# Running half of the tokens ahead from the end of attention into the second feed-forward

## The edit

Two spare buffers (`OB = 2`) hold the outputs of the last two pairs. Pairs 6 and 7 are no longer projected into feature rows: `project_rows` uses the attention output as the stationary operand, 128 tokens at a time, and adds into a PSUM bank of token rows, into which `turn_rows` has first turned the sum of pairs 0 to 5. Half A goes through all of this, the norms and the turning of `z` before half B; the order of the norms changes with it. The first expert of the second feed-forward (`HEAD = FC = 4` chunks) runs as 4 units of 256 columns for half A and 4 for half B; the other 28 chunks stay as they were. The transposes that filled TensorE's wait are gone here: `IDLE_TURNS` loses its third entry, and `END_TURNS` is defined and not used. The low part of half A's hidden activations moves from VectorE to GpSimd. Cut to its core:

```diff
+    OB = 2
...
+    psR = [psY[:, 0:HS].rearrange("p (j e) -> p j e", e=E), psT[:]]
+    psR = [rows[:, 0:HALF] for rows in psR]
...
-    IDLE_TURNS = [(26, 4, 4), (22, 3, 7), (45, 2, 7)]
+    IDLE_TURNS = [(26, 4, 4), (22, 3, 7)]
+    END_TURNS = (6, 6)
+    HEAD = FC
+    Z_TURN = 2
...
+    def unit_half(g):
+        return (g - NC) // HEAD if NC <= g < NC + 2 * HEAD else None
+    def unit_cols(g):
+        return slice(0, S) if unit_half(g) is None else cols[unit_half(g)]
+    def room_of(g):
+        return slice(0, S) if unit_half(g) is None else slice(0, HS)
+    def chunk_of(g):
+        return g if g < NC + HEAD else g - HEAD
...
+        for norm in (("y", 0, 0), ("z", 2, 0), ("y", 0, 1), ("z", 2, 1)):
             norm_scale(norm)
+        for n in range(HEAD):
+            low_h(NC + n)
         feed_forward(1)
...
+        def second_feed_forward():
+            output_stats(0)
+            scale_output(0)
+            output(0)
+            dve.wait_ge(x2_done, 1)
+            norm_stats(("z", 2, 0), lambda j: x_a[:, j])
+            norm_z(("z", 2, 0), lambda j: x_a[:, j])
+            low_last_o(1)
+            low_z(2, 0)
+            output_stats(1)
+            scale_output(1)
+            hidden(NC)
+            output(1)
+            dve.wait_ge(x2_done, 2)
+            norm_stats(("z", 2, 1), lambda j: x_a[:, j])
+            hidden(NC + 1)
+            norm_z(("z", 2, 1), lambda j: x_a[:, j])
+            hidden(NC + 2)
+            low_z(2, 1)
+            for n in range(3, NC + HEAD + 1):
+                if n < NC + HEAD:
+                    hidden(NC + n)
+                if n > HEAD:
+                    low_h(NC + n - 1)
+            back_to_x(1, x_a, x_b)
...
+        def attention_end():
+            reciprocals(SLOTS - 1)
+            low_o(LAST - 1)
+            mix(SLOTS - 1)
+            copy_p(SLOTS - 3)
             nc.vector.scalar_tensor_tensor(x_a[:], beta_b[:].to_broadcast([P, J, E]), ATTN_SCALE, x_b[:],
                                            ALU.mult, ALU.add).then_inc(residual_done, 1)
             low_last_o(0)
-            low_last_o(1)
...
+        def second_feed_forward():
+            high_z(2, 0)
+            for n in range(NC + HEAD + 1):
+                if n < NC + HEAD:
+                    gates(NC + n)
+                if n == 2:
+                    high_z(2, 1)
+                if n >= 1:
+                    high_h(NC + n - 1)
+                if n >= 2 * HEAD and (due := split_due(1, n - HEAD)) is not None:
+                    split_high(*due)
+            act.wait_ge(d_done, 2 * NC + HEAD)
+            turn_copies()
...
+        def attention_end():
+            act.wait_ge(wo_done, LAST - 1)
+            nc.scalar.activation(turn_T[:], psY[:], ACT.Identity, bias=bo_s[:]).then_inc(y_T_done, 1)
+            copy_p(SLOTS - COPY)
+            copy_p(SLOTS - COPY + 1)
             nc.scalar.activation(act_warm[:], ident[:, 0:1], ACT.Silu)
+            high_last_o(0)
+            copy_p(SLOTS - 2)
+            copy_p(SLOTS - 1)
+            high_last_o(1)
...
+        def second_feed_forward():
+            pe.wait_ge(z_hi_done, HALVES * 2 + 1)
+            pe.wait_ge(w_split, lo_count(NE) - 1)
+            for n in range(NC + HEAD + DOWN):
+                g = NC + n
+                if n == HEAD:
+                    pe.wait_ge(z_hi_done, HALVES * 3)
+                if n < NC + HEAD:
+                    if n >= 2 * HEAD and chunk_of(g) % FC == 0:
+                        pe.wait_ge(w_split, lo_count(chunk_of(g) // FC) - 1)
+                    gate_up(g, (z_lo_done, HALVES * 2 + n // HEAD + 1) if n in (0, HEAD) else None)
+                if n >= DOWN:
+                    down(g - DOWN)
+                if n == Z_TURN:
+                    transpose_half(2, 1)
+            for half in range(HALVES):
+                pe.wait_ge(dT_copied, HALVES + half + 1)
+                turn_back(half).then_inc(dT_back, 1)
...
-        def project_last(half):
-            if half == 1:
+        def turn_rows(half):
+            if half == 0:
                 pe.wait_ge(y_T_done, 1)
-            pe.wait_ge(o_lo_done, LAST + half + 1)
-            three_pass(nc, psY[:, cols[half]], wo_hi[:, LAST], wo_lo[:, LAST], o_hi[:, cols[half]], o_lo[:, cols[half]],
-                       False, True, same_group=half == 1).then_inc(wo_done, 1)
+            else:
+                wait_copied(SPARE_T)
+            for n in range(HALF):
+                at = half * HS + n * P
+                nc.tensor.matmul(psR[half][:, n], turn_T[:, at:at + P], ident[:], start=n == 0, stop=False, skip_group_check=True)
+        def project_rows(g, half):
+            pe.wait_ge(o_lo_done, g + (half + 1 if g == LAST else 1))
+            for n in range(HALF):
+                at = slice(half * HS + n * P, half * HS + (n + 1) * P)
+                hi, lo = o_hi[:, g % OB, at], o_lo[:, g % OB, at]
+                nc.tensor.matmul(psR[half][:, n], hi, wo_hi[:, g], start=False, stop=False, skip_group_check=True)
+                nc.tensor.matmul(psR[half][:, n], hi, wo_lo[:, g], start=False, stop=False, skip_group_check=True)
+                last = nc.tensor.matmul(psR[half][:, n], lo, wo_hi[:, g], start=False, stop=g == LAST, skip_group_check=True)
+            if g == LAST:
+                last.then_inc(rows_done, 1)
...
+        def attention_end():
+            transpose_p(SPARE_T)
+            transpose_p(SPARE_T + 1)
+            weigh_last(0)
+            turn_rows(0)
+            project_rows(LAST - 1, 0)
+            project_rows(LAST, 0)
+            transpose_p(SPARE_T + 2)
+            transpose_p(SPARE_T + 3)
+            turn_rows(1)
+            weigh_last(1)
+            project_rows(LAST - 1, 1)
+            transpose_half(2, 0)
+            project_rows(LAST, 1)
...
```

More of the change, by code:

```diff
@@ L125, in program @@
     raw_o = room[:, QK + V:QK + V + O].rearrange("p (g e) -> p g e", e=E)
-    o_hi, o_lo = m.sb("o_hi", [P, S], F32R), m.sb("o_lo", [P, S], F32R)
+    OB = 2
+    o_hi, o_lo = m.sb("o_hi", [P, OB, S], F32R), m.sb("o_lo", [P, OB, S], F32R)
     gate, hid = e1[:, 0:2], e1[:, 2:4]
@@ L151, in program @@
     g_done, u_done, d_done = m.sem("g_done"), m.sem("u_done"), m.sem("d_done")
-    gate_done, hid_done, h_hi_done, h_lo_done = m.sem("gate_done"), m.sem("hid_done"), m.sem("h_hi_done"), m.sem("h_lo_done")
+    gate_done, hid_done, h_hi_done, h_lo_done, h_lo_pool = (
+        m.sem(n) for n in ("gate_done", "hid_done", "h_hi_done", "h_lo_done", "h_lo_pool"))
     dT_copied, dT_back, x_done = m.sem("dT_copied"), m.sem("dT_back"), m.sem("x_done")
@@ L160, in program @@
     pv_done, o_hi_done, o_lo_done, wo_done = m.sem("pv_done"), m.sem("o_hi_done"), m.sem("o_lo_done"), m.sem("wo_done")
-    y_T_done, y_turned, y_scaled, residual_done, x2_done = (
-        m.sem(n) for n in ("y_T_done", "y_turned", "y_scaled", "residual_done", "x2_done"))
-    NORMS = [("z", 0, 0), ("z", 0, 1), ("z", 1, 0), ("z", 1, 1), ("y", 0, 0), ("y", 0, 1), ("z", 2, 0), ("z", 2, 1)]
+    y_T_done, rows_done, y_scaled, residual_done, x2_done = (
+        m.sem(n) for n in ("y_T_done", "rows_done", "y_scaled", "residual_done", "x2_done"))
+    NORMS = [("z", 0, 0), ("z", 0, 1), ("z", 1, 0), ("z", 1, 1), ("y", 0, 0), ("z", 2, 0), ("y", 0, 1), ("z", 2, 1)]
     X_v, out_v = X[0].rearrange("(p j) e -> p j e", j=J), out[0].rearrange("(p j) e -> p j e", j=J)
@@ L189, in program, with low_ready, units @@
     DOWN = 4
-    IDLE_TURNS = [(26, 4, 4), (22, 3, 7), (45, 2, 7)]
+    IDLE_TURNS = [(26, 4, 4), (22, 3, 7)]
[10 more added lines that the diff above has]
+        return g if g < NC + HEAD else g - HEAD
+    def low_ready(g):
+        if NC <= g < NC + HEAD:
+            return h_lo_pool, g - NC + 1
+        return h_lo_done, g + 1 - (HEAD if g >= NC + HEAD else 0)
+    def units(chunks):
+        return chunks if chunks <= NC else chunks + HEAD
     def chunk(w, g):
-        return w[:, g // FC % RING, g % FC * P:(g % FC + 1) * P]
+        c = chunk_of(g)
+        return w[:, c // FC % RING, c % FC * P:(c % FC + 1) * P]
     def split_due(f, c):
@@ L271, in turned_at @@
     def turned_at(i):
-        return [s for s in range(SLOTS) if min(s + TURN, TURNED_LAST) == i]
+        return [i - TURN] if i >= TURN else []
     def copied_at(i):
-        return [s for s in range(SLOTS) if min(s + COPY, COPIED_LAST) == i]
+        return [i - COPY] if i >= COPY else []
     def pair_due(i, lags):
@@ L290, in bank_t @@
         return psT[:]
-    def half_due(i, lag):
-        return HALF_AT.index(i - lag) if i - lag in HALF_AT else None
     SCALED_V, SCALED_LESS, MIXED_V = (0, 2), (2,), (3,)
-    COPIED_V = (SLOTS - 3, SLOTS - 1)
+    COPIED_V = (SLOTS - 3,)
     def scaled_by_vector(i):
@@ L430, in mix, with low_h @@
                 nc.gpsimd.tensor_tensor(e1[:, i % E1], e1[:, i % E1], e2[:, i % E2], ALU.add).then_inc(probs_pool, 1)
+        def low_h(g):
+            at = room_of(g)
+            pool.wait_ge(h_hi_done, g + 1)
```

(143 more changed lines are left out.)

5 lines of the change are left out of this document (removed).

## What the kernel has to compute

```python
x = x + 0.5 * ffn(layernorm(x))
x = x + attention(layernorm(x))
x = x + 0.5 * ffn(layernorm(x))          # the same weights as the first
# x: 512 tokens x 128 features per core

def ffn(x):                               # 8 experts, all of them for every token, summed
    return sum((silu(x @ Wg[e]) * (x @ Wu[e])) @ Wd[e] for e in range(8))     # hidden 512 each

def attention(x):                         # 16 heads of 64; q1, q2, k1, k2 of 64 each
    P = softmax(q1 k1^T / 8) - lam * softmax(q2 k2^T / 8)
    y = concat(P @ v) @ Wo + bo           # Wo: 1024 x 128
    return layernorm(y) * gamma * 0.2 + beta * 0.2
```

## Baseline

| what | value |
|---|---|
| median of the runs | 335.43 us (335.09 to 349.78, 3 runs) |
| profiled execution, its own time | 335.48 us |
| its span (slowest core, core 4) | 333.3 us, granted clock 0.998 |
| spans of the 8 cores | 332.0 to 333.3 us |
| PE (TensorE matmul) busy | 319.3 us, 96% |
| DVE (VectorE) busy | 262.1 us, 79% |
| ACT (ScalarE) busy | 259.1 us, 78% |
| POOL (GpSimd) busy | 218.8 us, 66% |
| chain that ended last | PE 82%, DVE 11%, ACT 3% |
| idle transposes (L803) between attention and second feed-forward | 54 in the stretch from 254.9 to 262.7 us |

### One profiled run, no edit

The page is one execution under the profiler, slowest core; times in us unless marked ns, Lnnn a source line. Parts: engine busy times, 40 slices in busy tenths (PEclk is TensorE's granted clock), DMA queues, the critical chain, the costliest instruction groups (busy, mean ns, idle before and its releaser), DMA issues.

```text
span 333.3 us, 5208 instructions; the slowest of 8 cores (332.0 to 333.3 us)
## 1 busy us (share of the span) xinstructions
PE 319.3 (96%) x1652; PEld 216.0 (65%) x1652; DVE 262.1 (79%) x496; ACT 259.1 (78%) x566; POOL 218.8 (66%) x203
## 2 busy tenths in 40 slices
PE   8999999999898999999999999999898999999996
PEld 8688788887455554555554555554467788888884
DVE  3876789886889898899988888988896676666663
ACT  2878888884689987999989899898854377777762
POOL 2535677993199796999998898879952135555510
PEclk9999999999999999999999999999999999999999
DMA  6486756430000030000300000000000003332000
GB/s 158 154 219 126 213 141 156 115 94 3 0 2 2 0 94 3 0 0 2 84 15 0 0 2 1 3 0 0 2 0 4 0 0 84 104 95 96 3 0 31
DMA packets 21532, 16.73 MB, mean 50 GB/s; under 512 B 3289, under 2 KB 17410, under 8 KB 21506
## 3 DMA queue, kind: packets, MB, share of 16 engines
q1 hardware_dynamic: 21506, 16.41, 18.5%
HBM read 16.14 MB, written 0.26 MB: 49 GB/s over the span
## 4 chain that ended last, share of the span: by engine, by line
PE 82%; DVE 11%; ACT 3%; POOL 1%; issue 1%; DVEq 0%; POOLq 0%; ACTq 0%
PE psA L896 13%; PE psA L35 9%; PE psO L922 8%; PE psA L36 8%; PE psA L39 8%; PE psT L913 8%; PE psY L35 5%; PE psY L39 5%; PE psY L36 5%; DVE neg_max L550 3%; PE psM L35 3%; PE psT L803 2%; DVE e L557 2%; PE psM L39 2%; PE psM L36 2%; DVE k_lo L540 1%
## 5 line engine op out<-in xcount | busy, mean ns | idle before, releaser
L550 DVE TENSOR_REDUCE neg_max<-psA 128x1 f32<-128x512 f32 x128 | 82.0, 682 | 10.5 <-PE psA L896 10.0
L739 ACT ACTIVATE e<-psA,neg_max 128x512 f32<-128x512 f32 x128 | 87.2, 695 | 3.1 <-DVE neg_max L550 2.5
L512 DVE TENSOR_TENSOR e<-psA,e 128x512 f32<-128x512 f32 x64 | 44.2, 691 | 36.1 <-ACT e L695 26.4
L430 POOL TENSOR_TENSOR e<-e 128x512 f32<-128x512 f32 x48 | 63.2, 1316 | 5.6
L695 ACT ACTIVATE e<-psA 128x512 f32<-128x512 f32 x64 | 38.3, 599 | 24.6 <-PE psA L39 22.7
L424 POOL TENSOR_SCALAR e<-e,recips 128x512 f32<-128x512 f32 x48 | 42.2, 879 | 18.6 <-DVE recips L554 18.5
L746 ACT ACTIVATE room<-psT 128x512 f32<-128x512 f32 x60 | 36.6, 610 | 9.2 <-PE psT L913 9.0
L402 POOL TENSOR_TENSOR wd_lo<-raw_d,wd_hi 128x512 fp32r<-128x512 f32 x15 | 20.9, 1394 | 31.9 <-ACT wd_hi L680 31.9
L913 PE MATMUL psT<-ident,e 128*128 128x128 f32 x240 | 39.3, 286 | 0.1
L913 PEld LDWEIGHTS psT<-ident,e 128*128 128x128 f32 x240 | 25.2, 140 | 21.9 <-issue 20.1
L402 POOL TENSOR_TENSOR wg_lo<-raw_g,wg_hi 128x512 fp32r<-128x512 f32 x15 | 21.9, 1460 | 20.7 <-ACT wg_hi L680 20.7
(11 more groups left out here) (178 smaller groups left out, 724.1 us busy)
## 6 DMA issues: line engine op xcount, KB each, us to landing
raw_g<-in_L_ffn_Wg_dram SPq DMA_DIRECT2D x16, 256.0 KB, 3.1
raw_u<-in_L_ffn_Wu_dram SPq DMA_DIRECT2D x16, 256.0 KB, 3.7
raw_d<-in_L_ffn_Wd_dram SPq DMA_DIRECT2D x16, 256.0 KB, 4.8
room<-in_L_attn_Wq_dram SPq DMA_DIRECT2D x4, 256.0 KB, 7.7
room<-in_L_attn_Wk_dram SPq DMA_DIRECT2D x4, 256.0 KB, 7.0
room<-in_L_attn_Wv_dram SPq DMA_DIRECT2D x2, 256.0 KB, 5.9
room<-in_L_attn_Wo_dram SPq DMA_DIRECT2D x2, 256.0 KB, 5.8
x_a<-in_L_attn_X_dram SPq DMA_DIRECT2D x2, 128.0 KB, 2.5
```

Of the source, the lines that this page charges most:

```text
L430: nc.gpsimd.tensor_tensor(e1[:, i % E1], e1[:, i % E1], e2[:, i % E2], ALU.add).then_inc(probs_pool, 1)
L512: nc.vector.tensor_tensor(hid[:, g % 2], psU[g % 2], gate[:, g % 2], ALU.mult).then_inc(hid_done, 1)
L550: nc.vector.tensor_reduce(neg_max[:, i % E1, n:n + 1], psA[i % 2][:, n], axis=AX_X, op=ALU.max, negate=True).then_inc(max_done, 1)
L739: nc.scalar.activation(e, psA[i % 2][:, n], ACT.Exp, bias=neg_max[:, i % E1, n:n + 1], accum_out=sums[:, i % E1, n:n + 1]).then_inc(exp_do ...
```

## On the chip

New time over old: 0.9977, so close to no change.

The changed kernel takes 334.76 us (median of 20 runs) against 335.46 us (20 runs) for the kernel before: ratio 0.9977, 95% interval 0.997 to 0.9985, so 0.7 to 0.8 us faster. The profiled execution took 334.76 us; its slowest core, core 2, has a span of 333.0 us. On the two other chips, where the experiments ran, the kernel before took 343.6 us with a mean granted clock of 0.96, so there a kernel is compared with the changed kernel on the same chip, or by cores at full clock.

A forecast was written before the change was run, and what follows sets the result against it. One chain, not an engine, was taken to bound the kernel where the change acts: 263.3 + 0.4 - 2.1 gives 261.6 against 262.42 us, about 0.8 us gained; with some clock risk 334.7 us, range 332.4 to 337.4.

The forecast's parts named there:

- the gain of the overlap: Start of the second feed-forward: its work was to stand at 261.6 us instead of 262.42, about 0.8 us gained.
- The start of the first half's output norm: End of attention, VectorE: half A's norm at about 251.6 us instead of 253.93, 2.3 us sooner, weighing from about 247.2.
- The first half's gate and up passes: Start of the second feed-forward: half A's passes near 257.5 us, its chain running without half B's steps between.
- The turning of the second half's z: Ahead of half B's feed-forward: turning at about 263.3 us, behind half A's turning and norms, after 2.1 us of half units.
- The clock: TensorE's wait before half B's turning: clock falls to 1.2 GHz for 4 us of full work, costing 2 us, about 336.6.
- Passes over 256 columns: Half units on TensorE: passes follow each other after 0.11 us, so halving costs no TensorE time.

## Afterwards

### Why the prediction came out right, and where its steps missed

**The main cause.** The change lets TensorE do three half units (the gate and up passes of one expert's first three chunks for 256 tokens, 2.1 us of its work) before the second half of the tokens is ready. With the wait that the change leaves open filled by idle transposes, the changed kernel takes 333.34 us, 2.1 us less than the 335.46 us of the kernel before. (The two were measured on different chips; unaltered, the changed kernel took 334.76 us on the one and 334.72 us on the other.) With these units undone, the wait filled in the same way and the earlier start of the first half kept, cores at full clock need 331.9 to 333.7 us, as before the change (332.0 to 333.3) and 2 us more than with the units and the filled wait (329.9 to 331.7). Of the 2.1 us the change gives back 1.4 us: it dropped the idle transposes, TensorE stands for 2.50 us ahead of the second half of the tokens, and the granted clock is 0.50 for about 3.4 us of full work. The same kernel with 20 idle transposes in that wait, on the same chip, takes 333.34 us instead of 334.72 us.

**The total.** 334.7 us was predicted, 334.76 measured; the gain was put at about 0.8 us, and the medians differ by 0.70 us. The nearness is luck in part: the gain of the overlap was put at 0.8 us where it is 2.1 us, and the fall of the clock was left out of the sum where it costs 1.4 us. That the gain comes from real work placed ahead of the second half, and that the clock stands against it, was right.

**The start of the first half's output norm, put at 251.6 us: it was 250.56.** The step took weighing to begin behind a copy at about 247.2 us. It begins at 246.47, as soon as two more slots are turned, and from there to the norm it is 4.1 us where 4.4 were allowed. The lead is 3.4 us instead of 2.3. The first half's gate and up passes start at 256.63 us, where about 257.5 was forecast.

**The turning of the second half's z, put at 263.3 us: it was 261.83.** This is the term that was mis-sized by most. The second half's last projection starts right behind the first half's turning, at 255.91, and its norm at 256.83. The turning is only 0.5 us later than in the kernel before (261.31), and 0.4 us of that is a VectorE step held up by GpSimd, as shown below. The first pass behind it starts at 262.17 us where the feed-forward of the kernel before starts at 262.42, with 2.1 us of its work already done. So the real gain ahead of the clock is 262.42 - 262.17 + 2.1 = 2.35 us, not 0.8. About 0.5 us of that is lost again in the half units even at full clock: the copy at the end would be due at 327.0 us and comes at 327.5 with the wait filled, once the two traces are aligned. In that trace about 0.2 us goes to the wait for the low part of the second half's z, and most of the rest to the spacing of the passes over 256 columns.

**The clock, held to be a risk and priced at 2 us, with 4 us at 1.2 GHz: it fell in every profiled core of the changed kernel, and cost 1.4 us.** It stood as the way to the other side, not in the sum, and with the small gain that was forecast it would have ended at 336.6 us. It did fall, in all 8 cores (mean granted clock 0.992 to 0.995), but for 3.4 us, and against a gain of 2.1 us instead of 0.8. The Trainium skill, "TensorE: Matmul & The Clock Gate", Part 1, says that the array's clock is at half rate by default and only activity releases it; the trace agrees, with 0.50 behind the 2.50 us wait and 1.00 in the same place with the wait filled.

**Passes over 256 columns were to cost nothing: nearly right.** They start 0.119 us apart at full clock where half of a pass over 512 columns is 0.116 us; over the 54 passes behind the turning this makes nearly 0.2 us.

### What to carry to other kernels

When halves of the work overlap across a stage, ask what the main engine does in the hole that stays between them: the profile of the new order shows a wait of 2.5 us, and its price of 1.4 us is paid in the slow passes behind it. Running one half ahead through a chain of small steps brings nothing by itself if the other half still ends at the old time; it pays only by the real work of the bottleneck engine that is placed ahead of the second half. If idle work held the clock in the old order, move it into the new hole rather than delete it.

### What the runs showed of the hardware that was not expected

**GpSimd delays a VectorE operation on the path.** The change moves the low part of the first half's hidden activations to GpSimd. In the changed kernel it starts 0.08 us ahead of VectorE's last step before the second half is turned. Timeline of core 2:

```profile
260.96 0.73 POOL L458 TENSOR_TENSOR q_hi<-e,k_hi 128x256 fp32r<-128x256 f32 x1
261.04 0.99 DVE L509 TENSOR_SCALAR z<-x_a,mv,rstd 128x128 f32<-128x128 f32 x2 [0.44 <-POOL rstd L418]
```

and all four of these operations of that core (durations of one in ns):

```profile
L509 DVE TENSOR_SCALAR z<-x_a,mv,rstd x4: 333/344/733, 254.9 to 261.7; 128x128 f32<-128x128 f32 x4
```

One of the four takes 733 ns where the median is 344; it ends at 261.77 us, GpSimd's operation at 261.69. All 8 cores of this execution have one such step of 730 to 735 ns, each behind a GpSimd operation. With the first expert over all columns again nothing runs on GpSimd there, the longest is 345 ns, and the turning behind it comes 0.4 us earlier (260.98 + 0.45 = 261.43 us against 261.83; the 0.45 us align the two traces at a step of attention, 244.51 and 244.96). The Trainium skill, "SBUF — State Buffer", Who interferes with whom, says that VectorE's two-port modes, which `tensor_scalar` can enter, and GpSimd share a port pair, and that whoever issues first holds it for the whole instruction. The trace agrees: GpSimd's operation issued first, and VectorE's took 733 instead of 344 ns. Moving that GpSimd work elsewhere was not tried.

**Plain idle transposes hold the clock.** The Trainium skill, "TensorE: Matmul & The Clock Gate", Part 4, says that full rate does not engage for transposes. Here 20 transposes of float32 in the wait kept the granted clock at 1.00, where it fell to 0.50 without them; the measurement decides.

**A granted clock of 0.81 that came on some chips, and there only with some orders of the work.** On the two chips of the experiments the kernel before (20 runs) always took 343 us or more, with a mean granted clock of 0.96 or less on its cores, while the half-unit kernels (12 runs) took 333.1 to 334.9 us there with means of 0.992 and above. Windows of core 3 of the changed kernel with its first expert over all 512 columns again:

```profile
267.00:268.00 1.00, 1.00 (x6) 0.82 (x5) 1.00 (x2) 0.76 (x3) 0.00 (x0) 1.00 0.00 0
268.00:270.00 2.00, 2.00 (x9) 1.65 (x8) 1.65 (x4) 1.66 (x5) 0.00 (x0) 0.81 0.00 0
...
320.00:330.00 10.00, 10.00 (x40) 8.32 (x39) 5.71 (x10) 5.33 (x10) 2.83 (x2) 0.81 0.00 0
```

It holds 0.81 from 268 us to the end of the work, and costs 8 us (341.5 us for this core, 331.9 and 333.1 us for the two that stayed at 1.00). The Trainium skill, "TensorE: Matmul & The Clock Gate", Part 1, Seeing it yourself, tells of a peak-current limit that takes the whole die to 13/16 (0.8125) of the clock once three of its cores run dense matmuls. The level fits; the rest does not hold here, and the measurement decides: on the first chip the kernel before ran with a mean of 0.998 or more on all 8 cores, and in this run cores 6 and 7 stayed at 1.00 while cores 4 and 5 of the same die had a mean of 0.96. Why the kernels whose second feed-forward starts with half units escape it is open: the changed kernel and the one with its wait filled both do, so it is not the idle wait. There the change is worth 2.6% (334.72 against 343.61 us, ratio 0.974, 0.9724 to 0.9755), of which only the 0.7 us of the first measurement are explained here.
